# Attention over pairs of heads as one pipeline with the residual rows in DRAM, and other stage borders, in a one-core graph-and-attention network

## The chip, the core and the metric
The kernel runs on one core of a Trainium2 chip. The core's engines work side by side, each through its own list of instructions, and order is kept by semaphores: PE (TensorE, matmuls; PEld is its weight load), DVE (VectorE), ACT (ScalarE), POOL (GpSimd) and SP (SyncE, which here issues nearly all DMAs). The metric is the device time of one execution in microseconds (us). Three runs of the kernel before gave 3285.94 to 3287.14 us, with a median of 3286.45.

## The reference
Two layers act on `x` [1250, 768] (1250 graph nodes, 12 heads of 64). What the change touches is the softmax attention of layer 1, and the borders of several other stages:

```python
def _attention(x, qkv_w, qkv_b, proj_w, proj_b):
    qkv = (x @ qkv_w + qkv_b).reshape(B, N, 3, HEADS, hd).transpose(2, 0, 3, 1, 4)
    q, k, v = (qkv[0], qkv[1], qkv[2])
    attn = jax.nn.softmax(jnp.einsum('bhnd,bhmd->bhnm', q, k) * hd ** (-0.5), axis=-1)
    o = jnp.einsum('bhnm,bhmd->bhnd', attn, v).transpose(0, 2, 1, 3).reshape(B, N, C)
    return o @ proj_w + proj_b
...
x = x + _attention(_layer_norm(x, ln1_g, ln1_b), qkv_w, qkv_b, proj_w, proj_b)
xn = _layer_norm(x, ln2_g, ln2_b).reshape(B * N, C)
x = x + _moe_mlp(xn, ...)
```

Ahead of it stand, in order: a graph attention whose edges are counted into a 1250 x 1250 matrix (`counts_T`), an attention without softmax (`mix0`, elu+1 of q and k, divided by the row sums), a dense feed-forward, a graph convolution (`gcn`) and a second linear attention (`mix1`). Behind it stands a mixture of experts (MoE).

## The kernel before
The 1250 rows lie as 10 tiles of 125 partitions (`TT` = 125, `NT` = 10), or transposed with 768 features as 6 tiles of 128. Wide matmuls go in three `CHUNKS` of 418, 416 and 416 columns. Every stage is a block: each engine has a list written out by hand, all engines meet at the block's end, and GpSimd then clears the semaphores of the stage before (`new_stage`). Nothing crosses a block's end except what is already in flight.

**stage_attention** (L1604) loops over 6 pairs of heads (`KT`). Per pair PE projects q (L1703) and k (L1707) over all rows, then v by tiles of rows (`project_v`, L1714), two tiles ahead of the sampled scores of head 0 (`sample`, L1728). A sample is one 125 x 418 block of raw scores whose maximum DVE takes (`most`, L1869); 30 of them per head give the maximum of each row, which PE turns (`turn_maxima`, L1733) and DVE writes into extra rows of `q_b` (`shift`, L1875), so that the later scores come out of PE already lowered. The samples use banks 6 and 7 in turn, and each waits for DVE to have read the one two before. Then come 20 steps (10 key tiles for each of two heads): PE makes the scores of the next step (`scores`, L1745 and L1746, one matmul of the high parts and one of the low parts of each chunk), ACT takes the exponent into `att_prob` (L1821), and PE multiplies with v (`weigh`, L1756), which has an f32 matmul of two passes for each chunk. The 30 samples of head 1 stand inside the first steps, four to a step. ACT copies each head's sums out (`take`, L1814), and DVE takes the reciprocal of 64 x 1250 denominators (L1880) and multiplies (L1882). q, k and v of a pair have one buffer, so that the next pair's projection begins when the last step is over. POOL copies q into `q_b` (L1694).

**stage_rows** (L270) is the projection back to rows with its residual and layer norm. At `att_proj` it holds the residual rows `z_rows` and `x_rows` in SBUF. PE waits for the gate weights (L410) and DVE for gain and offset (L527) before anything else.

**stage_adjacency** (L66) counts edges, loads `x_rows` (L125) and leaves `counts_T`. **stage_gat_project** (L548) stores `counts_T` to DRAM (L588) and waits for that at its end (L592), since mix0 uses the same memory. **stage_mix0** (L914) loops over 6 pairs with a reciprocal of the whole width (L1067) at each pair's end. **stage_gat_attend** (L702) loads `u_wide` and `v_wide` as rows broadcast to 125 partitions (L749). It already has the other form of reciprocal: one row of denominators is gathered into 20 x 125 (L759), inverted there (L851), stored to DRAM and loaded back broadcast (L764).

## Time and profile before
| stage | from (us) | what bounds it there |
|---|---|---|
| adjacency, layer norm | 0 | PE and DVE |
| gat_project | 346 | chain, then the DMA of `counts_T`; its first matmul at 351.5, end at 400.7 |
| mix0 | 401 | PE |
| mix0_proj | 725 | PE |
| gat_rows, gat_attend | 810 | DVE |
| ln1, ffn0 | 1200 | chain, PE |
| gcn | 1360 | PE |
| mix1, mix1_proj | 1587 | PE |
| attention | 2063 | PE; first matmul 2076.0, first scores 2133.4, last product 2856.1 |
| att_proj | 2867 | PE |
| MoE | 2990 | PE |

The profiled execution took 3285.61 us in all. Its span, from the first to the last instruction, is 3283.7 us, with a mean granted TensorE clock of 0.940 of full speed. Over the span PE is busy 86%, DVE 57%, ACT 24%, POOL 3%; the DMA engines move 39 GB/s on average. A stage begins where SP issues its first DMA or an engine its first instruction, and its bound is read from which engine is busy in it and which waits.

### The profile page before, as it was taken

The numbers are of one execution on the slowest core, as the hardware profiler recorded it, in microseconds if no ns is written. First come the engines' busy times: TensorE is split into PE (matmuls) and PEld (weight loads), VectorE is DVE, ScalarE is ACT, GpSimd is POOL, SyncE is SP. The second block draws the span as 40 slices with busy tenths as digits, with TensorE's granted clock in tenths as the row PEclk, the third lists the DMA queues.
The fourth block names the chain that finished last, engine by engine and source line by source line (L and its number), as shares of the span: only waits on it lengthen the run. The fifth ranks groups of instructions, "written<-read, shape, count | busy, mean of one in ns | idle before, by whom it ended". The sixth has DMA issues, their size and how long they took to land. (4 is left out here: it accounts for less than half of the span.)

```text
span 3283.7 us, 34811 instructions
## 1 busy us (share of the span) xinstructions
PE 2808.9 (86%) x10948; PEld 1845.0 (56%) x10949; DVE 1859.4 (57%) x3035; ACT 775.9 (24%) x1346; POOL 102.0 (3%) x109
## 2 busy tenths in 40 slices
PE   6887499978788866899999968699998999795998
PEld 4555376755334344555677755466666666554665
DVE  7887289972899962810064646445446455454222
ACT  0112211110556631110011115132332322300121
POOL 0000000000000000000000000100000000000222
PEclk9999699989899977999999979899999999996999
DMA  1000211111111101000100010100000000026632
GB/s 51 0 0 0 100 38 59 40 59 75 58 62 51 49 8 34 34 0 0 32 21 27 16 34 1 31 1 15 0 15 15 0 15 0 17 90 223 174 82 47
DMA packets 89351, 129.30 MB, mean 39 GB/s; under 512 B 15890, under 2 KB 68072, under 8 KB 88905
## 3 DMA queue, kind: packets, MB, share of 16 engines
q1 hardware_dynamic: 83235, 110.11, 9.9%
q0 software_dynamic: 6048, 18.31, 2.6%
q8 instruction: 40, 0.66, 0.1%
q14 instruction: 28, 0.23, 0.0%
HBM read 106.44 MB, written 24.83 MB: 40 GB/s over the span
## 5 line engine op out<-in xcount | busy, mean ns | idle before, releaser
L893 PE MATMUL bank<-gat_ring,ft_one 125*128 125x418 f32 x720 | 279.0, 528 | 69.9 <-DVE gat_ring L843 69.9
L1756 PE MATMUL bank<-att_prob,att_v 125*128 125x418 f32 x720 | 286.0, 513 | 2.7 <-ACT att_raw L1814 2.7
L1869 DVE TENSOR_REDUCE att_top<-bank 125x1 f32<-125x418 f32 x360 | 203.4, 589 | 143.2 <-PE bank L1728 138.6
L1821 ACT ACTIVATE att_prob<-bank 125x418 f32<-125x418 f32 x360 | 162.5, 521 | 418.4 <-PE bank L1746 418.3
L893 PEld LDWEIGHTS bank<-gat_ring,ft_one 125*128 125x128 f32 x720 | 130.1, 191 | 216.8 <-issue 109.2
L253 PE MATMUL bank<-y_mem,hot_dst 125*125 x1125 | 215.9, 345 | 35.9 <-DVE y_mem L201 31.7
L253 PEld LDWEIGHTS bank<-y_mem,hot_dst 125*125 x1125 | 154.0, 137 | 96.9 <-issue 56.4
L1036 DVE CUSTOM_DVE_ANT_0 counts_T<-a_wide,no_edge 125x1250 bf16<-125x1250 f32 x120 | 174.9, 1458 | 54.2 <-DMA a_wide<-a_rows_dram 35.2
L201 DVE TENSOR_SCALAR y_mem<-node_ids,edge_cols 125x1250 f16 x375 | 203.5, 543 | 0.0
L1880 DVE RECIPROCAL att_inv<-att_raw 64x1250 f32<-64x1250 f32 x12 | 95.5, 7959 | 174.6 <-ACT att_raw L1814 174.6
L806 ACT ACTIVATE gat_ring<-gat_ring,a_cols 125x1250 f32<-125x1250 f32 x120 | 159.3, 1335 | 131.6 <-DVE gat_ring L838 130.8
L838 DVE SCALAR_TENSOR_TENSOR gat_ring<-v_wide,a_shift,u_wide 125x1250 f32<-125x1250 f32 x120 | 180.1, 1502 | 14.6 <-DMA v_wide<-uv_rows_dram 14.6
L387 PE MATMUL bank<-mix_proj_w,o_T 128*125 128x384 f32 x480 | 161.5, 499 | 19.0 <-DMA mix_proj_w<-in_L_mix_w_proj_dram 15.0
L1745 PE MATMUL bank<-att_q_a,att_k_a 128*125 128x418 f32 x360 | 167.0, 464 | 9.5 <-DVE att_q_b L1875 9.5
L1728 PE MATMUL bank<-att_k_a,att_q_a 128*125 128x418 f32 x360 | 145.3, 447 | 34.3 <-DVE att_top L1869 34.0
L843 DVE SCALAR_TENSOR_TENSOR gat_ring<-gat_ring,counts_T 125x1250 f32<-125x1250 f32 x120 | 173.5, 1446 | 0.2 <-ACT gat_ring L806 0.2
L1756 PEld LDWEIGHTS bank<-att_prob,att_v 125*128 125x128 f32 x720 | 136.0, 190 | 56.6 <-issue 56.0
L1512 PE MATMUL bank<-mix_w,y_mem 128*125 128x256 f32 x720 | 159.6, 381 | 0.0
L993 PE MATMUL bank<-counts_T,y_mem 128*125 128x256 f32 x720 | 156.4, 379 | 0.0
L993 PEld LDWEIGHTS bank<-counts_T,y_mem 128*125 128x125 f32 x720 | 135.2, 188 | 21.8 <-issue 1.9
L1512 PEld LDWEIGHTS bank<-mix_w,y_mem 128*125 128x125 f32 x720 | 134.6, 189 | 21.2 <-issue 1.9
L387 PEld LDWEIGHTS bank<-mix_proj_w,o_T 128*125 128x125 f32 x480 | 91.9, 193 | 85.8 <-DMA mix_proj_w<-in_L_mix_w_proj_dram 15.7
(391 smaller groups left out, 4143.2 us busy)
## 6 DMA issues: line engine op xcount, KB each, us to landing
moe_w<-in_L_ffn_w_dram SPq DMA_DIRECT2D x16, 1152.0 KB, 14.6
a_wide<-a_rows_dram SPq DMA_DIRECT2D x12, 610.4 KB
u_wide<-uv_rows_dram SPq DMA_DIRECT2D x12, 610.4 KB
v_wide<-uv_rows_dram SPq DMA_DIRECT2D x12, 610.4 KB
counts_T<-in_L_mix_w_qkv_dram SPq DMA_DIRECT2D x18, 384.0 KB, 4.3
mix_w<-in_L_mix_W_qkv_dram SPq DMA_DIRECT2D x18, 384.0 KB, 3.4
att_w<-in_L_ffn_qkv_w_dram SPq DMA_DIRECT2D x18, 384.0 KB, 4.3
counts_dram<-counts_T SPq DMA_DIRECT2D x1, 6103.5 KB
```

Source lines behind the costliest of these rows:

```text
L201: op = dve.tensor_scalar(hot_src[:, bass.ds(slot, 1), e].squeeze(1), node_ids16[:, :], edge_cols[:, 0, e, bass.ds(t, 1)], None, ALU.is_equal)
L253: op = pe.matmul(ps[n][0:TT, 0:w], hot_dst[:, bass.ds(slot, 1), e].squeeze(1), hot_src[:, bass.ds(slot, 1), e, c0:c0 + w].squeeze(1), star ...
L387: op = pe.matmul(ps[2 * (t % 2) + h][0:TT, 0:HALF], linear["src"][:, k, cols], w_sb[:, k, part], start=(k == 0), stop=(k == kt - 1))
L838: dve.scalar_tensor_tensor(out=ring[:, i % SLOTS], in0=v_wide[:, h], scalar=g.a1_shift[:, j, bass.ds(2 * p + h, 1)], in1=u_wide[:, h], op0 ...
L843: dve.scalar_tensor_tensor(out=ring[:, i % SLOTS], in0=ring[:, i % SLOTS], scalar=1.0, in1=g.counts_T[:, i % NT], op0=ALU.min, op1=ALU.mul ...
L893: op = pe.matmul(ps[3 * h + n][:, 0:w], ft_one[:, h, j], ring[:, i % SLOTS, c0:c0 + w], start=(j == 0), stop=(j == NT - 1))
L993: op = pe.matmul(ps[3 + t // 2][0:TT, (t % 2) * 256:(t % 2) * 256 + 256], src[:, kk, t * TT:(t + 1) * TT], w[:, kk, 1:3, :], start=(kk == ...
L1036: dve.tensor_tensor_reduce(masked[:, :], a1_wide[:, h], g.no_edge[:, b], 1.0, -BIG, ALU.subtract, ALU.max, pair_max[:, b, h:h + 1]).then_i ...
L1512: op = pe.matmul(ps[KV_BANKS[b]][0:TT, (t % 2) * 256:(t % 2) * 256 + 256], src[:, kk, t * TT:(t + 1) * TT], w[:, kk, 1:3, :], start=(kk == ...
L1745: pe.matmul(ps[3 + n][0:TT, 0:wd], k_a[:, h, j * TT:(j + 1) * TT], q_a[:, h, c0:c0 + wd], start=True, stop=False)
L1756: op = pe.matmul(ps[n][:, 0:wd], v[:, j, h:h + 2], prob[:, i % 2, c0:c0 + wd], start=(j == 0), stop=(j == NT - 1))
L1869: dve.tensor_reduce(top[:, s % MC // NC, s % NC:s % NC + 1], ps[6 + s % 2][0:TT, 0:wd], AX_X, ALU.max).then_inc(reduced, 1)
```

## The change
It has four parts.

1. Attention becomes one pipeline. q, k, v and their low parts get a second buffer, placed where `z_rows` (`y_mem`) and `x_rows` lay. These two are stored to DRAM at the stage's start (`parked`). Projection, samples and turns of the next pair become "side items", each one bank wide (banks 6 and 7 in turn), put between the products of the current pair. The loop over pairs is written out. POOL's copy into `q_b` becomes two more ACT instructions per chunk, and the reciprocal goes by the gathered form. PE no longer waits for POOL's fills before the first projection.
2. `att_proj` loads the parked rows back, tile by tile, and waits per tile. The waits for gate weights, gain and offset move to their first use.
3. `counts_T` is stored to DRAM at the end of the adjacency stage; the wait for it stays where it was. mix0 takes the gathered reciprocal, carried into the next pair, and gets `a1_wide` of a head as soon as that head's maxima are done. gat_attend loads head 1's rows after DVE has begun on head 0's.
4. DMAs over 125 partitions are split in 112 and 13 (`SPRAY`).

```diff
+SPRAY = ((0, 112), (112, TT))
...
+                    sp.dma_start(g.x_rows[p0:p1, :, :], x.rearrange("(t p) f -> p t f", p=TT)[p0:p1]).then_inc(x_loaded, 16)
+                sp.wait_ge(kept, NT + 1)
+                for p0, p1 in SPRAY:
+                    sp.dma_start(g.counts_dram[p0:p1], g.counts_T[p0:p1, :, :]).then_inc(g.spilled, 16)
+                sp.wait_ge(x_loaded, 32)
...
+                for t in range(NT):
+                    for n, (to, rows_of) in enumerate(parked):
+                        for p0, p1 in SPRAY:
+                            sp.dma_start(to[p0:p1, t], rows_of[p0:p1, t]).then_inc(unparked[n][t], 16)
...
                 def gates(t):
+                    if t == 0:
+                        pe.wait_ge(gate_loaded, 16)
                     pe.wait_ge(kept, t + 1)
                     for k in range(KT):
...
-                if gate is not None:
-                    pe.wait_ge(gate_loaded, 16)
...
+                        if t == 0:
+                            dve.wait_ge(gb_loaded, 64)
...
                     for wide_t, o in ((u_wide, 0), (v_wide, H)):
-                        sp.dma_start(wide_t[:, h], g.uv_dram[bass.ds(p * 2 + h + o, 1), :].partition_broadcast(TT)).then_inc(uv_loaded[h], 16)
+                        for p0, p1 in ((0, 112), (112, TT)):
+                            sp.dma_start(wide_t[p0:p1, h], g.uv_dram[bass.ds(p * 2 + h + o, 1), :].partition_broadcast(p1 - p0)).then_inc(uv_loaded[h], 16)
...
-                for h in range(2):
-                    load_uv(0, h)
+                load_uv(0, 0)
+                sp.wait_ge(high_s, 1)
+                load_uv(0, 1)
...
+                def spread(q):
+                    sp.wait_ge(taken, 3 * q + 4)
+                    for h in range(2):
+                        sp.dma_start(few[NT * h:NT * (h + 1), :], den[64 * h:64 * h + 1, :]).then_inc(gathered, 16)
+                    sp.wait_ge(inv_s, q + 1)
+                    sp.dma_start(inv_dram, few[:, :]).then_inc(inv_stored, 16)
+                    sp.wait_ge(inv_stored, 16 * q + 16)
+                    for h in range(2):
+                        sp.dma_start(den[64 * h:64 * h + 64, :],
+                                     inv_dram[NT * h:NT * (h + 1), :].rearrange("(o b) n -> o (b n)", o=1).partition_broadcast(64)).then_inc(inv_loaded, 16)
...
-                        sp.wait_ge(maxed, n2 * p + 1)
-                        sp.dma_start(a1_wide[:, h], g.a1_dram[bass.ds(2 * p + h, 1), :].partition_broadcast(TT)).then_inc(wide_s[h], 16)
+                        if q is not None:
+                            sp.wait_ge(maxed, n2 * q + NT * (h + 1) + 1)
+                        for p0, p1 in ((0, 112), (112, TT)):
+                            sp.dma_start(a1_wide[p0:p1, h], g.a1_dram[bass.ds(2 * p + h, 1), :].partition_broadcast(p1 - p0)).then_inc(wide_s[h], 16)
...
+                def invert(q):
+                    dve.wait_ge(gathered, 32 * q + 32)
+                    dve.reciprocal(few[:, :], few[:, :]).then_inc(inv_s, 1)
+                def norm(q):
+                    dve.wait_ge(inv_loaded, 32 * q + 32)
+                    oq = o_T[:, bass.ds(q, 1), :].squeeze(1)
+                    dve.tensor_tensor(oq, oq, den[:, :], ALU.mult).then_inc(done, 1)
...
-                    for n, (c0, wd) in enumerate(CHUNKS):
-                        dve.wait_ge(taken, 3 * p + n + 2)
-                        dve.reciprocal(inv[:, c0:c0 + wd], inv[:, c0:c0 + wd]).then_inc(inv_s, 1)
-                    for n, (c0, wd) in enumerate(CHUNKS):
-                        dve.wait_ge(inv_s, 3 * p + n + 1)
-                        op = dve.tensor_tensor(o_T[:, bass.ds(p, 1), c0:c0 + wd].squeeze(1), q_low[:, c0:c0 + wd], inv[:, c0:c0 + wd], ALU.mult)
-                    op.then_inc(done, 1)
...
+    def of_pair(r):
+        return [("q", n, 0) for n in range(NC)] + [("k", n, 0) for n in range(NC)] + [("v", b, 0) for b in range(3)]
+    def maxima(h):
+        return [("max", h, s) for s in range(MC)] + [("turn", h, 0)]
+    def first_items():
+        made, sampled = of_pair(0), maxima(0)
+        items = made[0:6]
+        for b in range(3):
+            items += sampled[10 * b:10 * b + 10] + made[6 + b:7 + b]
+        return items + sampled[MC:]
+    def items(r, i):
+        own_max = maxima(1)
+        if i < 7:
+            return [(r,) + x for x in own_max[4 * i:4 * i + 4]]
+        if i == 7:
+            return [(r,) + x for x in own_max[28:30]]
+        later = [] if r + 1 == KT else [(r + 1,) + x for x in of_pair(r + 1)]
+        if i == 8:
+            return [(r,) + own_max[MC]] + later[0:1]
+        if i < 13:
+            return later[2 * i - 17:2 * i - 15]
+        if r + 1 == KT or i == 19:
+            return []
+        if i < 18:
+            return [(r + 1,) + x for x in maxima(0)[6 * i - 78:6 * i - 72]]
+        return [(r + 1,) + maxima(0)[MC]]
+    number = {}
...
+        q_a = [g.sb(c, "att_q_a0", [P, 2, N], F32R), nc.alloc_sbuf_tensor_at("att_q_a1", [P, 2, N], F32R, offset=spare[0])]
...
+        k_b = [g.sb(c, "att_k_b0", [P, 2, N], F32R), nc.alloc_sbuf_tensor_at("att_k_b1", [P, 2, N], F32R, offset=spare[1])]
+        v = [g.sb(c, "att_v0", [TT, NT, 3, 64], F32), nc.alloc_sbuf_tensor_at("att_v1", [TT, NT, 3, 64], F32, offset=spare[1] + 8 * N + 16)]
...
+                def load_w(r):
+                    if r >= 1:
+                        sp.wait_ge(side_made, number[(r - 1, "v", 2, 0)] + 1)
+                    for n in range(3):
+                        sp.dma_start(w[:, :, n], w_qkv.rearrange("(k f) (n m) -> f k n m", f=P, n=3)[:, :, n, r * P:(r + 1) * P]).then_inc(loaded[n], 16)
+                def spread(a):
+                    h = a % 2
+                    sp.wait_ge(taken, NC * (a + 1))
+                    sp.dma_start(den_few[:, h, :], raw[other[h].start:other[h].start + 1, h, :]).then_inc(gathered, 16)
+                    sp.wait_ge(inv_s, a + 1)
+                    sp.dma_start(inv_dram[NT * h:NT * (h + 1), :], den_few[:, h, :]).then_inc(inv_stored, 16)
+                    sp.wait_ge(inv_stored, 16 * (a + 1))
+                    sp.dma_start(den[own[h], :], inv_dram[NT * h:NT * (h + 1), :].rearrange("(o b) n -> o (b n)", o=1).partition_broadcast(64)).then_inc(inv_loaded, 16)
...
+                for to, rows in parked:
+                    for p0, p1 in SPRAY:
+                        sp.dma_start(to[p0:p1], rows[p0:p1]).then_inc(parked_s, 16)
+                load_w(1)
+                for r in range(KT):
+                    if r >= 1:
+                        spread(2 * r - 1)
+                    spread(2 * r)
+                    if r + 2 < KT:
+                        load_w(r + 2)
+                spread(2 * KT - 1)
...
+                def side(r, kind, a, b):
+                    s = number[(r, kind, a, b)]
+                    bank = ps[6 + s % 2]
+                    if s >= 2:
+                        pe.wait_ge(side_free, s - 1)
+                    if kind in ("q", "k"):
+                        n = ("q", "k").index(kind)
+                        c0, wd = CHUNKS[a]
+                        if a == 0:
+                            pe.wait_ge(loaded[n], 16 * r + 16)
+                        for kk in range(KT):
+                            op = pe.matmul(bank[:, 0:wd], w[:, kk, n], src[:, kk, c0:c0 + wd], start=(kk == 0), stop=(kk == KT - 1))
+                    elif kind == "v":
+                        t0, t1 = THIRDS[a]
+                        if a == 0:
+                            pe.wait_ge(loaded[2], 16 * r + 16)
...
+                    elif kind == "max":
+                        t, n = b // NC, b % NC
+                        c0, wd = CHUNKS[n]
+                        if a == 0 and b == 0:
+                            pe.wait_ge(side_free, number[(r, "k", NC - 1, 0)] + 1)
+                        op = pe.matmul(bank[0:TT, 0:wd], q_a[r % 2][:, a, t * TT:(t + 1) * TT], k_a[r % 2][:, a, c0:c0 + wd],
+                                       start=True, stop=True)
+                    else:
+                        pe.wait_ge(maxed, 2 * r + a + 1)
+                        op = pe.matmul(bank[0:NT, 0:TT], neg_top[:, :], g.ident[0:TT, 0:TT], start=True, stop=True)
...
+                def weigh(r, i, n):
+                    h, j = i // NT, i % NT
+                    c0, wd = CHUNKS[n]
+                    pe.wait_ge(exped, NC * (STEPS * r + i) + n + 1)
+                    if j == 0 and 2 * r + h >= 1:
+                        pe.wait_ge(taken, NC * (2 * r + h - 1) + n + 1)
+                    if i == 0:
+                        pe.wait_ge(side_free, number[(r, "v", 2, 0)] + 1)
+                    op = pe.matmul(ps[n][:, 0:wd], v[r % 2][:, j, h:h + 2], prob[:, i % 2, c0:c0 + wd], start=(j == 0), stop=(j == NT - 1))
+                    if n == NC - 1:
+                        op.then_inc(summed, 1)
...
+                        elif r + 1 < KT:
+                            scores(r + 1, 0)
+                        todo = items(r, i)
                         for n in range(NC):
...
+                            for x in todo[len(todo) * n // NC:len(todo) * (n + 1) // NC]:
+                                side(*x)
...
+                    for to in ((q_a, q_b) if kind == "q" else (k_a,)):
+                        for h in range(2):
+                            op = act.activation(to[r % 2][own[h], h, c0:c0 + wd], bank[own[h], 0:wd], ACT.Identity,
+                                                bias=bias_qk[own[h], n, r:r + 1])
+                    op.then_inc(high_s, 1)
...
+                        if i == 3 and r >= 1:
+                            invert(2 * r - 1)
+                        if i == 6 and r >= 1:
+                            norm(2 * r - 1)
+                        if i == 12:
+                            invert(2 * r)
+                        if i == 14:
+                            norm(2 * r)
+                        for x in items(r, i):
+                            side(*x)
```

Two places on the engines' lists follow. On PE, in the attention stage, this stood in a pair behind the k projection (L1714 is v, L1728 a sample of head 0), with no product near it:

```order
L1727 REGISTER_ALU
L1728 MATMUL bank<-att_k_a,att_q_a 125x418
L1727 REGISTER_ALU
L1728 MATMUL bank<-att_k_a,att_q_a 125x416 x2
L1714 MATMUL bank<-att_w,zn_T 125x128 x6
L1727 REGISTER_ALU
L1728 MATMUL bank<-att_k_a,att_q_a 125x418
L1727 REGISTER_ALU
L1728 MATMUL bank<-att_k_a,att_q_a 125x416
L1727 REGISTER_ALU
L1728 MATMUL bank<-att_k_a,att_q_a 125x416
L1714 MATMUL bank<-att_w,zn_T 125x128 x6
```

Now this is step 9 of the first pair (L1873 is the product, L1861 and L1862 the scores of the next step, L1830 a chunk of the next pair's projection):

```order
L1873 MATMUL bank<-att_prob,att_v 128x418
L1830 MATMUL bank<-zn_T,att_w 128x416 x6
L1873 MATMUL bank<-att_prob,att_v 128x416
L1830 MATMUL bank<-zn_T,att_w 128x416 x6
L1873 MATMUL bank<-att_prob,att_v 128x416
L1861 MATMUL bank<-att_q_a,att_k_a 125x418
L1862 MATMUL bank<-att_q_b,att_k_b 125x418
L1861 MATMUL bank<-att_q_a,att_k_a 125x416
L1862 MATMUL bank<-att_q_b,att_k_b 125x416
L1861 MATMUL bank<-att_q_a,att_k_a 125x416
L1862 MATMUL bank<-att_q_b,att_k_b 125x416
```

The projection has moved from ahead of the steps to between their products. v and the samples of the next pair's head 0 moved likewise, into steps 11 to 17, six samples to a step from step 13 on.

On SP, at the start of att_proj, this stood behind the projection's six weight loads:

```order
L344 DMA att_proj_bias_wide<-in_L_ffn_proj_b_dram 125x768
L346 DMA att_proj_wg<-in_L_ffn_gate_w_dram 128x6x8
L352 DMA att_proj_gb_rows<-in_L_ffn_ln_g_dram 125x768
L352 DMA att_proj_gb_rows<-in_L_ffn_ln_b_dram 125x768
L360 DMA moe_y_dram<-att_proj_flat 112x768
L360 DMA moe_y_dram<-att_proj_flat 13x768
```

Now 40 reload rows (L357) stand in their place. The last of them and what follows them:

```order
L357 DMA x_rows<-parked_x_dram 13x768
L359 DMA att_proj_wg<-in_L_ffn_gate_w_dram 128x6x8
L366 DMA att_proj_gb_rows<-in_L_ffn_ln_g_dram 112x768
L366 DMA att_proj_gb_rows<-in_L_ffn_ln_g_dram 13x768
L366 DMA att_proj_gb_rows<-in_L_ffn_ln_b_dram 112x768
L366 DMA att_proj_gb_rows<-in_L_ffn_ln_b_dram 13x768
L375 DMA moe_y_dram<-att_proj_flat 112x768
```

The gate weights, gain and offset (L359, L366) are now queued behind both tensors, 20 x 384 KB.

## Rows read from the trace of the kernel before
**Rows 1.** The windows by stage: length; busy PE, PEld, DVE, ACT, POOL; clock; DMA share; GB/s.
```profile
407.00:728.00 321.00, 289.79 (x1128) 212.42 (x1128) 282.60 (x420) 44.87 (x89) 0.00 (x0) 0.97 0.14 44
...
2065.00:2870.00 805.00, 728.14 (x2976) 496.52 (x2976) 404.46 (x534) 230.11 (x475) 24.57 (x21) 0.97 0.04 10
...
2870.00:2990.00 120.00, 103.72 (x420) 63.54 (x420) 67.54 (x110) 12.11 (x40) 0.00 (x0) 0.91 0.28 90
```

**Rows 2.** The timeline of PE in the attention stage: start, duration, what, idle before.
```profile
2075.97 14.26 PE L910 MATMUL bank<-zn_T,att_w 128*128 128x418 f32 x36 [15.77 <-POOL att_block_mask L1687]
...
2207.27 12.77 PE L910 MATMUL bank<-zn_T,att_w 128*128 128x418 f32 x36
...
2232.47 2.78 PE L1714 MATMUL bank<-att_w,zn_T 128*125 128x128 f32 x24
...
2263.22 0.68 PE L1745 MATMUL bank<-att_q_a,att_k_a 128*125 128x418 f32 x1 [1.59 <-DVE att_q_b L1875]
...
2290.06 0.67 PE L1745 MATMUL bank<-att_q_a,att_k_a 128*125 128x418 f32 x1
...
2294.14 0.68 PE L1745 MATMUL bank<-att_q_a,att_k_a 128*125 128x418 f32 x1
...
2301.52 0.68 PE L1745 MATMUL bank<-att_q_a,att_k_a 128*125 128x418 f32 x1
...
2304.77 0.67 PE L1745 MATMUL bank<-att_q_a,att_k_a 128*125 128x418 f32 x1
...
2337.06 8.22 PE L910 MATMUL bank<-zn_T,att_w 128*128 128x418 f32 x23
```

**Rows 3.** The windows around the end of the sampling phase of the second pair.
```profile
2257.90:2263.20 5.30, 2.20 (x6) 0.85 (x7) 4.61 (x8) 0.00 (x0) 0.00 (x0) 0.99 0.72 203
...
2263.20:2266.60 3.40, 3.38 (x10) 3.25 (x11) 0.00 (x0) 1.79 (x4) 0.00 (x0) 0.51 0.18 49
```

**Rows 4.** The groups by line: busy us, mean ns of one, idle before and its releaser.
```profile
L1869 DVE TENSOR_REDUCE att_top<-bank 125x1 f32<-125x418 f32 x360 | 203.4, 589 | 143.2 <-PE bank L1728 138.6
...
L1839 DVE SCALAR_TENSOR_TENSOR att_q_a<-bank,att_bias_qk,att_q_a 64x416 fp32r<-64x416 f32 (+1 forms) x36 | 23.4, 650 | 71.1 <-ACT att_q_a L1795 70.7
...
L1882 DVE TENSOR_TENSOR o_T<-att_raw,att_inv 64x1250 f32 x12 | 17.5, 1456 | 1.8
...
L1795 ACT ACTIVATE att_q_a<-bank,att_bias_qk 64x416 fp32r<-64x416 f32 (+1 forms) x36 | 21.7, 603 | 0.5
```

**Rows 5.** The waits of the DMA queue's own engine: total us, times, longest.
```profile
SPq L592 <- DMA counts_dram<-counts_T: 21.9, 1, 21.9
```

**Rows 6.** The windows of a 125-partition transfer and of 112-partition ones.
```profile
352.00:375.00 23.00, 20.67 (x141) 19.47 (x141) 6.84 (x53) 8.72 (x20) 0.00 (x0) 0.78 0.31 131
...
2897.50:2898.50 1.00, 1.00 (x8) 0.83 (x7) 0.68 (x2) 0.00 (x0) 0.00 (x0) 1.00 0.95 283
```

**Rows 7.** The timeline at the end of the adjacency stage and of the start of gat_attend.
```profile
315.72 1.35 ACT L221 ACTIVATE no_edge<-staged,far 125x1250 f32 x1
...
830.19 4.38 DVE L838 SCALAR_TENSOR_TENSOR gat_ring<-v_wide,a_shift,u_wide 125x1250 f32<-125x1250 f32 x3 [14.58 <-DMA v_wide<-uv_rows_dram]
```

**Rows 8.** The timeline of att_proj, and of the first GpSimd work behind it.
```profile
2867.43 2.81 SPq L343 DMA_DIRECT2D att_proj_w<-in_L_ffn_proj_w_dram  x6
...
2879.78 18.00 PE L387 MATMUL bank<-att_proj_w,o_T 128*125 128x384 f32 x48 [23.67 <-DMA att_proj_wg<-in_L_ffn_gate_w_dram]
...
2897.62 0.81 PE L398 MATMUL bank<-ident,att_proj_flat 125*128 125x125 f32 x6
...
2993.51 0.15 POOL L2032 MEMSET moe_lower<- 125x64 f32 x1 [246.75 <-issue]
```

**Rows 9.** The timeline at the end of gat_attend and of the attention stage.
```profile
1186.25 0.51 ACT L794 ACTIVATE gat_agg<-bank 64x416 f32<-64x416 f32 x1
...
1196.16 1.46 DVE L855 TENSOR_TENSOR gat_agg<-gat_agg,gat_den 128x1250 f32<-128x1250 f32 x1 [6.31 <-DMA gat_den<-gat_inv_dram]
...
2857.59 7.96 DVE L1880 RECIPROCAL att_inv<-att_raw 64x1250 f32<-64x1250 f32 x1 [22.40 <-ACT att_raw L1814]
```

463 lines of the change are left out of this document (219 added, 244 removed).

## The prediction, made before the changed kernel was run
> **What bounds the kernel now.** I read the stages first [rows 1]: in attention PE is busy 728 of 805 us while DVE has 404 and ACT 230, so PE is the bound and 77 us of its idle time are all that a better order can return. In mix0 PE has 290 of 321 us, DVE 283: two engines near the bound. Then the timeline of one attention pair on PE [rows 2]: q and k take 25.2 us (2207.27 to 2232.47), v and the samples of head 0 30.75 us (to 2263.22), the 20 steps 73.84 us (to 2337.06); a pair is 129.8 us. In the sampling phase the groups by line [rows 4] show who is late: DVE idles 143.2 us ahead of its 360 maxima, 138.6 of it for PE's samples of head 0, and PE in turn waits for DVE to free the bank. At the phase's end the granted clock goes from .99 to .51 after 5.3 us in which PE works 2.2 [rows 3]. Last come the borders: SP waits 21.9 us for `counts_T` [rows 5], the first projected tile of att_proj starts at 2879.78 after 23.67 us idle [rows 8], gat_attend's DVE waits 14.58 us for broadcast rows [rows 7].
>
> All sums are made against the profiled execution of 3285.61 us (span 3283.7 and 1.9 around it); the median of the runs is 0.84 above it.
>
> **Part 3, counts_T.** The store of 6.25 MB moves from 350.5 to the end of the adjacency stage, where the last conversion of the tile ends at 317.1 [rows 7]. Over 125 partitions it moves 131 GB/s with 5 of 16 engines' share (.31); stores of 112 and 13 partitions show .95 and 283 GB/s [rows 6]. By the second rate it takes 22 us and is over near 339, ahead of gat_project's small loads (346): the wait of 21.9 us goes, and nothing else in that stage waits for a DMA at its end. If it keeps the old rate it ends near 364, the small loads and the first matmul slip by some 13 us, and 9 remain. I take **−21.9** (−9 to −21.9).
>
> The Trainium skill has this in *DMA: Bandwidth & Descriptors*, "Why a DMA increments its semaphore by 16 and not by 1": the number of engines is the largest one up to 16 that divides the partitions, 5 for 125, 16 for 112. The trace agrees with the 5, since .31 is 5 of 16 [rows 6]; the same page's "Rules for kernel authors" says of two transfers to disjoint partition halves "Don't bother — they serialize". That speaks against the split, and is weighed as a rival below.
>
> **Part 3, gat_attend.** DVE starts at 830.19 on rows issued from 818; four broadcasts of 0.625 MB, 2.5 MB in all, stand ahead of it. Now only two do, at the faster rate: 4.4 us and about 2 of latency, start near 824: **−6** (0 to −8).
>
> **Part 3, mix0.** The reciprocals that leave DVE hide behind PE, which has 290 of 321 us [rows 1]. What is left of DVE must still follow PE, and the last pair's gathered form comes out like attention's end (below). I take **0** (−12 to +3). The bias loads of ffn0_down and other borders give under a microsecond: **−0.5**.
>
> **Attention, the steady pair.** The items of the next pair now stand between the products. A step with four samples takes 4.08 us (2290.06 to 2294.14), one without 3.25 (2301.52 to 2304.77) [rows 2]: a sample costs PE 0.2 us wherever it stands. So head 0's samples cost 30 × 0.2 = 6.2, v 12.6 as before (120 matmuls, of which 24 take 2.78 with the emptying of the array [rows 2], some 2.5 in a row), together 18.8 of the old 30.75: 12 us come back. The half-speed stretch, 3.4 us of PE [rows 3], gives 1.7 when the clock stays up. From that go back:
> - Steps 13 to 17 hold six samples on two banks; DVE needs 0.589 each [rows 4], 3.5 us, and with a bank's round trip a bit over what PE needs for the step (3.25 + 1.2): 0.5 × 5 = 2.5.
> - The product with the reciprocal, 1.456 us on DVE [rows 4], stands among those samples in step 14: 1.4. The one in step 6 has fewer samples and hides.
> - The turn of the maxima before `scores(r+1, 0)`: DVE must write the shift; 1.0.
> - At step 10 ACT drains q (four instructions of 0.603 [rows 4]) ahead of the copies of head 0's sums: 1.2.
>
> A pair is then 129.8 − 13.7 + 6.1 = 122.2, **−7.6** for each of the five borders between pairs; as bounds, no give-back (116) and twice the give-back (128). k's drains (0.650 for each half of a chunk on DVE [rows 4]) are one to a step of 3.7 us and hide. The DMA chain of the gathered reciprocal takes under 7 us and has some 12 us from step 3 to 6 and 8 to 10 between steps 12 and 14; if it is late in the latter, DVE stands behind `norm` and PE behind the samples, up to 2 us a pair, inside the range.
>
> **Attention, its ends.** Head: PE waited 15.77 us for POOL's last fill until 2075.97 [rows 2]; now it waits for the weights only, near 2069. But then the items of the first pair go one bank at a time: q and k 27.7, k's last drain 3.8, three groups of ten samples with DVE as bound 17.4, v 12.6 behind them and not beside, turn and shift 5.3 [rows 3], and 4.5 lost at half clock. First scores at 2140.3, against 2133.4: +6.9; I take **+6**. The last pair has head 1's samples but no next pair: **−1.9** against 73.84. Tail: the reciprocal of the full width starts at 2857.59 and the stage is over by 2867.43 [rows 8, 9], 9.8 us. gat_attend shows the gathered form, 1186.76 to 1197.62 [rows 9], 10.9: **+1**. The parked store, 7.68 MB, is done near 2095 and first needed gone when the second pair's q is written, about 2170: hidden. ACT's two new copies per chunk and POOL's loss of them hide, as ACT has 230 of 805 us [rows 1]. Attention in all: 5 × (−7.6) + 6 − 1.9 + 1 = **−32.9** (−18 to −48).
>
> **Part 2, att_proj.** SP issues weights (2.36 MB), bias (.38), then 40 reloads (7.68 MB), and only then the gate weights, gain and offset (.8). All of this is queued in that order, 11.2 MB. PE's first projections need only the weights, 7 to 8 us, so they start about where they did or earlier. But the first turn back (now 2897.62, 30.2 us after the stage's start [rows 8]) waits for DVE's normalised tile, which needs gain and offset. At 283 GB/s [rows 6] 11.2 MB take 39.6 us; the weights move faster per byte, so 36 to 40. The first turn back comes near +38: **+8** (+3 to +25). The later tiles have their rows long before and PE its usual pace. SP's issues cost 0.43 us each, 17 us for 40, and don't bind. If the loads shared their bandwidth with nothing they could do better than 283; if each 13-partition piece runs at a lower rate, worse.
>
> In "Queues, rings and completion order" of the same page the Trainium skill says that each DMA engine takes its descriptors in ring order. The wait for the gate weights in the profile of before [rows 8] can't show it, and no run here does yet; if instead the small loads overtook, the +8 would be about 0.
>
> **Clears.** Twenty more semaphores are cleared by POOL ahead of the MoE stage's fills, whose first starts at 2993.51 [rows 8]; at some 0.075 us each: **+1.5**.
>
> **Sum.** −21.9 − 6 + 0 − 0.5 − 32.9 + 8 + 1.5 = −51.8. 3285.61 − 51.8 = 3233.8, and with 0.84 to the median 3234.7: **3235 us**.
>
> **Rivals.**
> - *Late reload.* If 112 and 13 partitions from DRAM run at 200 GB/s rather than 283, the gain and offset land near +55 and the term is +25: 3252. For it: 20 separate loads into many partitions; against it: 283 in a stretch with small stores. 12%.
> - *PE alone bounds the pair.* DVE's 404 us of 805 [rows 1] leave it slack in any step of average fill; then the give-backs (6.1 × 5) vanish: 3204. Against it: six samples want 3.5 us of DVE in a step of 4.5, ahead of the product's 1.456. 8%.
> - *The spill holds up gat_project.* At 131 GB/s the term is −9: 3248. 5%.
> - *The split doesn't help.* Both parts run one after the other at 131 GB/s: the reload takes 85 us, +58 in place of +8; gat_attend gives 0, the spill −9. 3235 + 50 + 6 + 13 = 3304, slower. Against it the .95 share in rows 6, where each store is split in the same way. 2%. This is what the page's "don't bother" would mean here.
> - *The side items stall PE.* Slower: 9 projections, 60 samples and 2 turns, 71 items a pair, share two banks, and each waits for an engine that may itself stand behind a DMA or a drain. The kernel is slower than before once an item costs more than 51.8 / 5 / 71 = 0.15 us beyond my count. At 0.24 us (a fifth of the 1.2 to 1.6 us of a round trip between engines, as the 1.59 idle before 2263.22 [rows 2]), 17 us a pair: 3320. For it: ACT's and DVE's lists are in strict order, and a late `norm` blocks samples. Against it: a step with four samples costs just 0.83 more than one without. 5%.
> - *The forecast*, attention within its own bounds: 3219 to 3250. 66%. The last 2% lie near no change, from a mix of such losses.
>
> The range is **3210 to 3262**: it holds the forecast with nearly all of its spread, the late reload, the late spill and a part of the faster rival. A measurement of this kernel can tell about 0.2%, 6.6 us, from no change. Faster by more: 0.91 (forecast, late reload, PE alone, late spill); within: 0.02 (the rest); slower: 0.07 (the split and the stall).
>
> **What would show it.** From one pair's first product to the next one's 122 us, with the clock near 1.0 all through; 128 or more says that the give-backs are larger, and the idle time before PE's side items names who. SP's wait of 21.9 us gone, with the DMA share above .9 from 317 on. In att_proj the first turn back 38 us after the stage's start, released by the chain behind gain and offset. The first scores near 2140 less what the earlier stages gave. The prediction is wrong if PE's idle time in attention stays above 50 us, or if the reload runs well below 283 GB/s.

## The result, and the profile after it

The changed kernel took 3240.59 us (median of 4 runs, 3238.92 to 3241.75) against 3286.8 of the kernel before on the same chip: 0.9856 of its time, with a 95% interval of 0.9839 to 0.9873. The profiled execution took 3241.3 us with a span of 3239.2. The forecast was 3235, so the sum was right to 6 us; two of its terms were off by more than that, attention by 7.1 us one way and att_proj by 8.7 the other. One execution in all of this, one of four of the experiment with the reload over 125 partitions, took 13635.59 us and is left out; what held it up is not known.

The stages, each from its first DMA on SP to that of the next, in the two profiled executions:

| stage | before | after | change | forecast |
|---|---|---|---|---|
| adjacency, layer norm | 347.1 | 347.1 | 0.0 | 0 |
| gat_project | 53.7 | 33.0 | -20.7 | -21.9 |
| mix0 | 323.9 | 326.7 | +2.9 | 0 |
| mix0_proj, gat_rows | 93.4 | 93.7 | +0.3 | 0 |
| gat_attend, ln1 | 425.3 | 421.4 | -3.9 | -6 |
| ffn0, gcn, mix1, mix1_proj | 819.3 | 819.9 | +0.6 | -0.5 |
| attention | 804.8 | 764.7 | -40.0 | -32.9 |
| att_proj | 123.3 | 140.0 | +16.7 | +8 |
| MoE | 292.9 | 292.8 | -0.2 | +1.5 |

Stages that no edit touches move between executions (adjacency from 344.4 to 348.8 us, gcn from 218.7 to 222.0 over the profiles of this study, att_proj from 140.0 to 142.7 in those that leave it as it is in the changed kernel), so a stage is read against its own start. Changes are taken from the times before rounding. Of the attention stage's timeline on PE (start, duration, what, idle before it), in order of time, with one row of DVE:

```profile
2045.96 28.12 PE L1830 MATMUL bank<-zn_T,att_w 128*128 128x418 f32 x72 [6.72 <-DMA att_w<-in_L_ffn_qkv_w_dram]
...
2077.59 0.61 PE L1844 MATMUL bank<-att_k_a,att_q_a 128*125 128x418 f32 x2 [3.52 <-DVE att_k_b L1958]
...
2084.29 7.64 PE L1837 MATMUL bank<-att_w,zn_T 128*125 128x128 f32 x48 [0.18 <-DVE att_top L1974]
...
2118.87 0.46 PE L1861 MATMUL bank<-att_q_a,att_k_a 128*125 128x418 f32 x1 [1.69 <-DVE att_q_b L1982]
...
2237.72 0.46 PE L1861 MATMUL bank<-att_q_a,att_k_a 128*125 128x418 f32 x1 [0.72 <-DVE att_q_b L1982]
...
2295.44 0.94 PE L1873 MATMUL bank<-att_prob,att_v 125*128 125x418 f32 x2 [1.34 <-ACT att_raw L1924]
...
2334.26 0.67 PE L1861 MATMUL bank<-att_q_a,att_k_a 128*125 128x418 f32 x1
...
2334.84 1.44 DVE L1992 TENSOR_TENSOR o_T<-att_raw,att_den 64x1250 f32<-64x1250 f32 x1
...
2339.15 0.67 PE L1861 MATMUL bank<-att_q_a,att_k_a 128*125 128x418 f32 x1
...
2343.95 0.68 PE L1861 MATMUL bank<-att_q_a,att_k_a 128*125 128x418 f32 x1
...
2358.46 0.46 PE L1861 MATMUL bank<-att_q_a,att_k_a 128*125 128x418 f32 x1 [0.65 <-DVE att_q_b L1982]
...
2720.64 0.46 PE L1861 MATMUL bank<-att_q_a,att_k_a 128*125 128x418 f32 x1 [0.65 <-DVE att_q_b L1982]
```

PE now starts 4.2 us after the stage's start (2041.72) instead of 13.3 [rows 2]. The first scores of the pairs (L1861) stand at 2118.87, 2237.72, 2358.46 and, for the last, 2720.64: a pair takes 120.7 us, before 129.8 [rows 2]. The three rows of L1861 from 2334.26 on begin steps of six samples: 4.89 us for the one in which DVE also makes the product (the row at 2334.84), 4.80 without it. The windows of the same kernel (length; busy PE, PEld, DVE, ACT, POOL; clock; DMA share; GB/s):

```profile
317.00:339.00 22.00, 12.16 (x49) 9.05 (x49) 18.03 (x46) 10.80 (x26) 0.00 (x0) 0.50 0.76 248
...
2045.96:2118.87 72.91, 64.10 (x225) 40.91 (x225) 30.22 (x53) 12.13 (x19) 15.93 (x15) 0.80 0.38 121
...
2237.70:2358.40 120.70, 118.52 (x496) 81.52 (x496) 52.96 (x89) 40.06 (x84) 0.00 (x0) 1.00 0.06 16
...
2808.00:2850.00 42.00, 18.77 (x48) 10.42 (x48) 6.16 (x11) 0.29 (x1) 0.00 (x0) 0.70 0.93 265
```

The first holds most of the early store of `counts_T`. SP issued it at 315.57 (L132), 1.4 us before this window opens, and between 338 and 341 the DMA share is 0.02; over 315.57 to 338 the same view gives 279 GB/s at a share of .85, so the store took 22.4 us. The second is the attention stage's head, the third a steady pair, in which PE is busy 118.5 of 120.7 us. The fourth is att_proj with its reloads. The windows of the kernel before for the head and for a pair:

```profile
2075.97:2133.40 57.43, 49.23 (x225) 32.47 (x225) 29.83 (x53) 8.51 (x13) 2.44 (x2) 0.98 0.07 20
...
2207.27:2337.06 129.79, 121.13 (x498) 82.71 (x497) 67.41 (x89) 38.15 (x79) 2.45 (x2) 0.99 0.03 10
```

In the pair PE's idle time went from 8.7 to 2.2 us and its busy time from 121.1 to 118.5. In the head the same 225 matmuls cost 64.1 us of PE instead of 49.2, at a clock of .80 instead of .98. Over the whole attention stage PE's idle time went from 76.6 to 35.8 us; the prediction had named 50 as the bound above which it would be wrong.

Then att_proj of the changed kernel, from SP's issues, PE and DVE:

```profile
2806.43 2.74 SPq L351 DMA_DIRECT2D att_proj_w<-in_L_ffn_proj_w_dram  x6
...
2809.59 18.77 PE L402 MATMUL bank<-att_proj_w,o_T 128*125 128x384 f32 x48 [14.15 <-DMA att_proj_w<-in_L_ffn_proj_w_dram]
...
2832.19 8.26 SPq L366 DMA_DIRECT2D att_proj_gb_rows<-in_L_ffn_ln_g_dram  x2
...
2848.73 0.96 DVE L536 TENSOR_TENSOR att_proj_flat<-att_proj_flat,att_proj_gb_rows 125x768 f32<-125x768 f32 x1 [23.64 <-DMA att_proj_gb_rows<-in_L_ffn_ln_b_dram]
...
2850.74 1.51 PE L413 MATMUL bank<-ident,att_proj_flat 125*128 125x125 f32 x6 [22.38 <-DVE att_proj_flat L538]
...
2852.04 10.21 PE L402 MATMUL bank<-att_proj_w,o_T 128*125 128x384 f32 x24
...
2946.43 0.28 SPq L2125 DMA_DIRECT2D moe_rows<-moe_logits_dram  x1
```

The first projection starts 3.2 us after the stage's start, 9 us earlier than before [rows 8]. Gain and offset are there at 2848.7, 42.3 us after the start, as the last of 11.2 MB, and the first turn back follows at +44.3, where it stood at +30.2.

### The profile page after: what moved, and what is told of

Its sections match the earlier page's. It is cut to its first block and busy times, and to the rows that moved or that the text cites. A ratio compares the mean times of both kernels' runs of the same rounds, so it can differ in the third digit from the quotient of the medians.

```text
span 3239.2 us, 33562 instructions
## 1 busy us (share of the span) xinstructions
PE 2814.4 (87%) x10948; PEld 1851.3 (57%) x10949; DVE 1732.5 (53%) x3011; ACT 782.3 (24%) x1372; POOL 94.7 (3%) x104
## 5 line engine op out<-in xcount | busy, mean ns | idle before, releaser
L1873 PE MATMUL bank<-att_prob,att_v 125*128 125x418 f32 x720 | 306.1, 515 | 6.7 <-ACT att_raw L1924 6.7
L402 PE MATMUL bank<-mix_proj_w,o_T 128*125 128x384 f32 x480 | 161.3, 498 | 21.8 <-DMA mix_proj_w<-in_L_mix_w_proj_dram 17.7
L1844 PE MATMUL bank<-att_k_a,att_q_a 128*125 128x418 f32 x360 | 165.7, 505 | 8.0 <-DVE att_k_b L1958 3.5
L1861 PE MATMUL bank<-att_q_a,att_k_a 128*125 128x418 f32 x360 | 163.9, 455 | 5.6 <-DVE att_q_b L1982 5.6
L1830 PE MATMUL bank<-zn_T,att_w 128*128 128x416 f32 (+1 forms) x432 | 159.0, 519 | 6.7 <-DMA att_w<-in_L_ffn_qkv_w_dram 6.7
L1873 PEld LDWEIGHTS bank<-att_prob,att_v 125*128 125x128 f32 x720 | 134.1, 190 | 42.5 <-issue 31.5
```

The costliest lines, as they stand in the source:

```text
L402: op = pe.matmul(ps[2 * (t % 2) + h][0:TT, 0:HALF], linear["src"][:, k, cols], w_sb[:, k, part], start=(k == 0), stop=(k == kt - 1))
L1844: op = pe.matmul(bank[0:TT, 0:wd], q_a[r % 2][:, a, t * TT:(t + 1) * TT], k_a[r % 2][:, a, c0:c0 + wd], start=True, stop=True)
L1873: op = pe.matmul(ps[n][:, 0:wd], v[r % 2][:, j, h:h + 2], prob[:, i % 2, c0:c0 + wd], start=(j == 0), stop=(j == NT - 1))
```

## The experiments

All kernels but the last are the changed one with one edit, and their times stand beside its 3240.6. The number behind a time is its share of the time of the kernel before on the same chip, with a 95% interval. The kernel before took 3286.8 us on the chip of the result and 3288.1 to 3289.8 on the chips of the experiments, so a difference of up to 3 us from 3240.6 says nothing by itself; there the stages decide.

**Small loads first.** 

```diff
-                for t in range(NT):
-                    for n, (to, rows_of) in enumerate(parked):
-                        for p0, p1 in SPRAY:
-                            sp.dma_start(to[p0:p1, t], rows_of[p0:p1, t]).then_inc(unparked[n][t], 16)
                 if gate is not None:
                     sp.dma_start(wg[:, :, :], gate[0].rearrange("(k f) e -> f k e", f=P)).then_inc(gate_loaded, 16)
...
                             sp.dma_start(gb_rows[p0:p1, i], part.rearrange("(o m) -> o m", o=1).partition_broadcast(p1 - p0)).then_inc(gb_loaded, 16)
+                for t in range(NT):
+                    for n, (to, rows_of) in enumerate(parked):
+                        for p0, p1 in SPRAY:
+                            sp.dma_start(to[p0:p1, t], rows_of[p0:p1, t]).then_inc(unparked[n][t], 16)
```

> Gate weights, gain and offset of att_proj are issued ahead of the 40 reloads; the rest is the changed kernel (3240.6). Theory: the first turn back comes 44.3 us after the stage's start only because gain and offset land last. Ahead of the reloads, 3.5 MB at 265 to 283 GB/s, they are there at +16, tile 0 of the rows at +18, DVE's chain takes 8: first turn back near +27, the stage 17 us shorter, 3223. Rival: the queue's total of 11.2 MB or PE's clock after the wait decides, and the order of the loads changes little: first turn back beyond +38, 3235 to 3240.

Measured: 3217.51 us, 0.9787 [0.9771, 0.9804]. Four rows of its att_proj's timeline (SP's first issue, PE's first projection, DVE's first work, the first turn back), and a window:

```profile
2805.18 2.74 SPq L351 DMA_DIRECT2D att_proj_w<-in_L_ffn_proj_w_dram  x6
...
2808.30 18.81 PE L402 MATMUL bank<-att_proj_w,o_T 128*125 128x384 f32 x48 [13.99 <-DMA att_proj_w<-in_L_ffn_proj_w_dram]
...
2821.55 0.96 DVE L484 TENSOR_TENSOR y_mem<-y_mem,att_proj_bias_wide 125x768 f32<-125x768 f32 x1 [16.64 <-DMA y_mem<-parked_z_dram]
...
2829.15 0.86 PE L413 MATMUL bank<-ident,att_proj_flat 125*128 125x125 f32 x6 [2.04 <-DVE att_proj_flat L538]
...
2808.00:2826.00 18.00, 17.70 (x46) 10.08 (x47) 4.07 (x7) 0.17 (x1) 0.00 (x0) 0.82 1.02 293
```

The first turn back came 24.0 us after the stage's start, not 44.3, and the stage took 116.5 us instead of 140.0. The DMAs were as busy as ever (1.02 of the engines, 293 GB/s): the same bytes went in another order. The theory stands, and the loss was larger than the 17 us that I had given it. The first turn is now also 6.2 us earlier than in the kernel before (24.0 against 30.2): this much of PE's earlier start the late gain and offset had hidden.

**Reload over 125 partitions.**

```diff
-                        for p0, p1 in SPRAY:
-                            sp.dma_start(to[p0:p1, t], rows_of[p0:p1, t]).then_inc(unparked[n][t], 16)
+                        sp.dma_start(to[:, t], rows_of[:, t]).then_inc(unparked[n][t], 32)
```

> The reloads of att_proj are made over 125 partitions in one DMA each instead of 112 and 13; the rest is the changed kernel (3240.6). Theory: they then move 131 GB/s as the store of counts_T did before; 7.68 MB take 59 us instead of about 28, gain and offset land near +73, the kernel is 25 to 35 us slower, 3265 to 3275. Rival, two transfers to disjoint partitions serialize and the split brings nothing: 3240 and the same DMA share as with the split.

Measured: 3273.16 us (the median of three executions), 0.9950 [0.9930, 0.9970]. One row of PE's timeline and one window:

```profile
2883.75 1.51 PE L412 MATMUL bank<-ident,att_proj_flat 125*128 125x125 f32 x6 [54.59 <-DVE att_proj_flat L537]
...
2812.00:2870.00 58.00, 17.16 (x47) 9.41 (x45) 4.92 (x9) 0.29 (x1) 0.00 (x0) 0.65 0.38 144
```

The share is .38 instead of .93 and the rate 144 GB/s instead of 265; where only reloads run, from 2825 to 2865, it is .32 and 127 GB/s. The first turn back waits 54.6 us. The stage takes 172.7 us instead of 140.0, so the split is worth 33 us here. The rival is out. In *DMA: Bandwidth & Descriptors*, "Rules for kernel authors", the Trainium skill gives its rule against two transfers to disjoint partitions for halves that each use all 16 DMA engines; by the share, the whole of 125 partitions uses 5 of them here. The same page's way of choosing the number of engines ("Why a DMA increments its semaphore by 16 and not by 1": 5 for 125 partitions) agrees with the .32.

**Spill over 125 partitions.**

```diff
-                for p0, p1 in SPRAY:
-                    sp.dma_start(g.counts_dram[p0:p1], g.counts_T[p0:p1, :, :]).then_inc(g.spilled, 16)
+                sp.dma_start(g.counts_dram, g.counts_T[:, :, :]).then_inc(g.spilled, 32)
```

> The early store of counts_T is one DMA over 125 partitions instead of 112 and 13; the rest is the changed kernel (3240.6). Theory: it moves 131 GB/s with 5 engines, ends at 364 instead of about 339, and the small loads of gat_project (issued 347 to 350) stand behind it on those engines: its first matmul slips by some 13 us, 3252 to 3255. Rival: the small loads pass it, its end at 364 lies ahead of the wait for it at 379, and nothing changes: 3240.

Measured: 3257.26 us, 0.9899 [0.9883, 0.9916]:

```profile
317.00:347.00 30.00, 15.11 (x60) 11.23 (x60) 19.90 (x50) 12.82 (x31) 0.32 (x2) 0.50 0.32 134
...
365.35 0.48 PE L614 MATMUL bank<-ident,gat_w_rows 128*128 128x128 f32 x1 [22.48 <-DMA gat_attn_rows<-in_L_gnn_attn_r_dram]
```

gat_project's first matmul is released at 365.35 instead of 351.61, and the stage takes 46.7 us instead of 33.0. The store runs until 364 (a share of .30 from 347 to 364, .00 behind it), and the small loads issued at 347 to 350 are there only then: they stood behind it, as gain and offset do in att_proj.

**v ahead of its samples in the head.**

```diff
-            items += sampled[10 * b:10 * b + 10] + made[6 + b:7 + b]
+            items += made[6 + b:7 + b] + sampled[10 * b:10 * b + 10]
```

> In the first pair of attention each group of v stands ahead of its ten samples instead of behind them; the rest is the changed kernel (3240.6). Theory: PE's idle 3.5 us behind k lets the granted clock fall to .72, and it costs the rest of the head some 10 us; with v in that gap the clock stays near 1.0 and the kernel gains 3.5 + 8 to 10, 3227 to 3229. Rival: it is the groups of ten samples, in which PE waits for the bank, that hold the clock down; then only the gap goes, -3.5, 3237, and the clock of the head stays below .85.

Measured: 3236.48 us, 0.9839 [0.9823, 0.9856]:

```profile
2047.27:2113.33 66.06, 59.29 (x225) 37.23 (x225) 29.99 (x53) 12.13 (x19) 15.92 (x15) 0.86 0.45 149
...
2075.21 5.40 PE L1837 MATMUL bank<-att_w,zn_T 128*125 128x128 f32 x48
...
2113.33 0.71 PE L1861 MATMUL bank<-att_q_a,att_k_a 128*125 128x418 f32 x1 [1.61 <-DVE att_q_b L1982]
```

The gap of 3.5 us behind k is gone and the first group of v runs at full speed (5.40 us for 48 matmuls, 7.64 before the edit), but the clock over the head rises to .86 only; later groups are slow again. 6.9 us are gained up to the first scores, and 1.5 lost again behind them, where the scores still run at the lower clock (0.55 against 0.35 us). The time is the rival's (3237), the clock just above its bound of .85: the gap was one cause, and what holds the clock down behind it remains. That it is the groups of ten samples is the next experiment's question.

**v in fifths.** v of the first pair in five items of two tiles, each ahead of six samples.

```diff
+    def parts(r):
+        return THIRDS if r else tuple((t, t + 2) for t in range(0, NT, 2))
...
-        for b in range(3):
-            items += sampled[10 * b:10 * b + 10] + made[6 + b:7 + b]
+        for b in range(5):
+            items += made[6 + b:7 + b] + sampled[6 * b:6 * b + 6]
...
-                        t0, t1 = THIRDS[a]
+                        t0, t1 = parts(r)[a]
```

> In the first pair v comes in five items of two tiles, each followed by six samples, instead of three items behind ten samples each; the rest is the changed kernel (3240.6). Theory: in the head it is long rows of samples, in which PE waits for DVE behind each, that lower the granted clock (.79 in the changed kernel, .97 in the kernel before, where v lay between the samples tile by tile). Finer mixing raises it to .9 or more: first scores 58 to 62 us after PE's start instead of 72.9, kernel 3228 to 3231. Rival: mixing does not matter beyond the gap behind k that v fills; 66 us as with whole groups of v ahead, kernel 3236.

Measured: 3232.97 us, 0.9830 [0.9815, 0.9845]. The windows of the head and of its sampling part:

```profile
2045.62:2108.52 62.90, 55.36 (x224) 33.55 (x225) 30.17 (x55) 12.13 (x19) 15.87 (x15) 0.93 0.49 156
...
2072.00:2112.00 40.00, 32.46 (x168) 22.85 (x167) 23.12 (x43) 4.34 (x7) 7.44 (x7) 0.92 0.13 37
```

The clock of the sampling part is .92, the head 62.9 us instead of 72.9 (before: 57.4). Finer mixing works in the way the theory says, but a little less: the head came out just above its 58 to 62 us, the time above its 3228 to 3231. The attention stage took 756.2 us against 764.7.

**Half of each maximum.** 

```diff
-                        dve.tensor_reduce(top[:, t, n:n + 1], bank[0:TT, 0:wd], AX_X, ALU.max)
+                        dve.tensor_reduce(top[:, t, n:n + 1], bank[0:TT, 0:wd // 2], AX_X, ALU.max)
```

> Each sample's maximum is taken over the first half of its columns only (0.37 us on DVE in place of 0.59), the second half is left out; the rest is the changed kernel (3240.6). Theory: in the head the waits for DVE between samples hold PE's granted clock at .7 to .8; with PE no longer waiting the clock goes up and the head is 8 to 12 us shorter, 3229 to 3233, while the pair period stays at 120.7, since PE bounds the six-sample steps. Rival: DVE binds the six-sample steps too (pair below 119.5, another -6 or more, 3225); or the clock does not follow the waits and only 30 x 0.12 goes, 3237.

Measured: 3220.24 us, 0.9787 [0.9770, 0.9803]. Its head as a window, the gathers of a pair's second head on SP, and the first scores of two steps of six samples on PE:

```profile
2043.90:2109.10 65.20, 56.61 (x224) 36.72 (x224) 23.61 (x53) 12.13 (x19) 15.86 (x15) 0.88 0.42 134
...
2231.88 0.77 SPq L1768 DMA_DIRECT2D att_den_few<-att_raw  x1
...
2350.00 0.77 SPq L1768 DMA_DIRECT2D att_den_few<-att_raw  x1
...
2335.84 0.68 PE L1861 MATMUL bank<-att_q_a,att_k_a 128*125 128x418 f32 x1
...
2340.23 0.68 PE L1861 MATMUL bank<-att_q_a,att_k_a 128*125 128x418 f32 x1
```

The head is 7.7 us shorter, at a clock of .88. But the pair went from 120.7 to 118.1 too, and a step of six samples from 4.80 to 4.39: DVE's time for a sample does bind these steps, by 0.4 each, although PE shows no idle time in them. Five such steps make 2.0 of the 2.6 us; the steps of four samples went from 4.07 to 4.00 and make most of the rest. Head and pairs come to 7.7 + 5 x 2.6 = 20.7 us, beside 20.4 in the time and 19.7 in the stage. The theory's first half held (the head's 7.7 us against 8 to 12), its second fell to the rival.

**Samples spread wider.**

```diff
-        if i < 13:
+        if i < 11:
...
+        raw = [(r + 1,) + x for x in maxima(0)]
+        if i == 11:
+            return later[5:7] + raw[0:2]
+        if i < 14:
+            s = 4 * i - 46
+            return raw[s:s + 2] + later[i - 5:i - 4] + raw[s + 2:s + 4]
         if i < 18:
-            return [(r + 1,) + x for x in maxima(0)[6 * i - 78:6 * i - 72]]
+            return raw[5 * i - 60:5 * i - 55]
```

(`raw` are the next pair's 30 samples and turn of head 0.)

> The samples of the next pair stand four to a step beside v in steps 12 and 13, two in step 11, and five to a step in steps 14 to 17, instead of six to a step in 13 to 17; the rest is the changed kernel (3240.6). Theory: a step of six samples takes 4.81 us where PE's own work is 4.45, since DVE's 0.59 a sample and the two banks bind; with five or fewer PE binds: 1.8 us a pair less, pair period 118.9, kernel 3231.6. Rival: each sample costs PE a fixed bank wait wherever it stands; pair period 120.7 as it is, 3240.

Measured: 3240.58 us, 0.9854 [0.9837, 0.9870]. Two steps of five samples on PE, and the gathers on SP:

```profile
2344.06 0.67 PE L1867 MATMUL bank<-att_q_a,att_k_a 128*125 128x418 f32 x1
...
2348.61 0.68 PE L1867 MATMUL bank<-att_q_a,att_k_a 128*125 128x418 f32 x1
...
2242.55 0.77 SPq L1774 DMA_DIRECT2D att_den_few<-att_raw  x1
...
2362.98 0.77 SPq L1774 DMA_DIRECT2D att_den_few<-att_raw  x1
```

A step of five takes 4.55 us where one of six took 4.80; the pair comes to 120.4 instead of 120.7. Against a step without samples (3.24) that is 0.26 us a sample in steps of five and of six, and 0.21 in steps of four. So five to a step, which leaves two samples in some slots between two products, is not few enough, and my 1.8 us per pair shrank to 0.3. What a spread of no more than one sample to a slot would give wasn't tried.

**All side items in one step.**

```diff
-        if i == 8:
-            return [(r,) + own_max[MC]] + later[0:1]
-        if i < 13:
-            return later[2 * i - 17:2 * i - 15]
-        if r + 1 == KT or i == 19:
-            return []
-        if i < 18:
-            return [(r + 1,) + x for x in maxima(0)[6 * i - 78:6 * i - 72]]
-        return [(r + 1,) + maxima(0)[MC]]
+        if i == 8:
+            return [(r,) + own_max[MC]]
+        if r + 1 == KT or i != 18:
+            return []
+        return [(r + 1,) + x for x in first_items()]
```

> Projection, samples and turn of the next pair all stand in step 18, one after the other in the order of the first pair, instead of in steps 8 to 18; the double buffers, the gathered reciprocal and ACT's copies into q_b stay as in the changed kernel (3240.6). Theory: the placing between the products earns the 9.1 us a pair. Without it a pair is 71.3 us of steps, 25.2 of q and k and some 45 of v and samples at the clock of the head (.79), 141 us, 20 more for five pairs: 3335 to 3345. Rival: the gain came from the work taken off DVE and POOL; then the pair stays at or below the 129.8 us of before, at most 3286.

Measured: 3333.93 us, 1.0132 [1.0115, 1.0149]:

```profile
2260.50 0.77 SPq L1764 DMA_DIRECT2D att_den_few<-att_raw  x1
...
2398.88 0.77 SPq L1764 DMA_DIRECT2D att_den_few<-att_raw  x1
```

The pair takes 138.4 us, 17.7 more than with the items between the products and 8.6 more than before the change. Double buffers, the gathered reciprocal and ACT's copies are all in this kernel: what earns the gain is the placing. The items in one block, one bank at a time and with ten samples in a row, are worse than the order of the kernel before; a block mixed as finely as that one wasn't tried, so the 17.7 us are the worth of the placing against this block only.

**mix0's last reciprocal on DVE.**

```diff
-                spread(KT - 1)
...
-                invert(KT - 1)
-                norm(KT - 1)
+                for n, (c0, wd) in enumerate(CHUNKS):
+                    dve.wait_ge(taken, 3 * KT + n - 1)
+                    dve.reciprocal(den[:, c0:c0 + wd], den[:, c0:c0 + wd]).then_inc(inv_s, 1)
+                for n, (c0, wd) in enumerate(CHUNKS):
+                    dve.wait_ge(inv_s, KT + n)
+                    op = dve.tensor_tensor(o_T[:, KT - 1, c0:c0 + wd], o_T[:, KT - 1, c0:c0 + wd], den[:, c0:c0 + wd], ALU.mult)
+                op.then_inc(done, 1)
```

> The last pair of mix0 takes the reciprocal of its denominators over the whole width on DVE, as the kernel before does in every pair, in place of gather, store and broadcast; the rest is the changed kernel (3240.6). Theory: behind the last pair nothing hides the DMA chain of the gathered form, which makes the stage's tail 2.5 us longer than before; with the old form there mix0 ends 2.5 us earlier, 3238.1. Rival: the stage's 2.9 us come from its head (four loads of a1_wide in place of two) and the tail changes nothing: 3240.

Measured: 3238.50 us, 0.9846 [0.9829, 0.9862], which alone can't be told from 0.9856. The stage can: from its first weights to the next stage's, DVE and SP:

```profile
692.68 7.99 DVE L1135 RECIPROCAL counts_T<-counts_T 128x418 f32<-128x418 f32 x3 [0.30 <-DVE a_max L1128]
...
378.31 1.00 SPq L1013 DMA_DIRECT2D counts_T<-in_L_mix_w_qkv_dram  x2
...
702.38 3.09 SPq L351 DMA_DIRECT2D mix_proj_w<-in_L_mix_w_proj_dram  x3
```

324.1 us, against 326.7 with the gathered form (before the change 323.9).

**Four edits together**: small loads first, v in fifths, the wider spread, mix0's last reciprocal.

> Four edits in the changed kernel (3240.6) at once: att_proj's small loads ahead of the reloads (-23), v in fifths in the head (-4 to -12), the samples spread over more steps (-1.5), mix0's last reciprocal on DVE (-2.6). They lie in different stages, so if they add up: 3202 to 3210. If they do not add up, since the clock or a later wait takes it back: 3212 or more.

Measured (5 runs): 3204.47 us, 0.9742 [0.9729, 0.9755]. The edits add up in the time: the single ones gave 23.1, 7.6, 0.0 and 2.1 us, 32.8 together, and this one 36, with the 3 us between chips in each. Stage by stage it isn't shown: in the profiled execution, at 3210.67 us the slowest of the five, attention took 757.9 us and att_proj 119.7, against 756.2 and 116.5 with one edit alone; the 3.2 us of att_proj are little more than what it varies by. This version beats both kernels, by 84 us the kernel before and by 36 the changed one.

## Why the prediction was right, and where its steps were off

The sum is right in part by luck: the terms missed by +1.2 (counts_T), +2.1 (gat_attend), +2.9 (mix0), +1.3 (the other borders), -7.1 (attention), +8.7 (att_proj) and -1.7 us (clears), and these largely cancel. The four largest terms had their direction right; the others were put at 1.5 us or less.

**counts_T** (-21.9, measured -20.7): mechanism, rate and place as told. The store ran from 315.57 to 338 at 279 GB/s, where I had 283, and was done before the small loads; its share of .85 is below the .9 that I had named as a sign. What is left of the 21.9 is SP's wait of 1.6 us at the stage's end, for the store of `a_rows`. The bound of 13 us for a slow store that holds the small loads up was measured at 13.7.

**gat_attend** (-6, measured -3.9). The rows of mix0's end and of this stage's start in the changed kernel:

```profile
694.89 1.56 SPq L1002 DMA_DIRECT2D mix_den_few<-counts_T  x2
...
706.78 1.33 SPq L351 DMA_DIRECT2D mix_proj_w<-in_L_mix_w_proj_dram  x3
...
800.44 0.77 SPq L767 DMA_DIRECT2D u_wide<-uv_rows_dram  x2
...
807.56 4.38 DVE L857 SCALAR_TENSOR_TENSOR gat_ring<-v_wide,a_shift,u_wide 125x1250 f32<-125x1250 f32 x3 [9.53 <-DMA v_wide<-uv_rows_dram]
```

DVE starts 7.1 us after the stage's first load, before 12.15 [rows 7]: -5.0, close to what I had. The other 1.1 us came back behind the last pair's gather, ahead of the layer norm. From the gather (1157.62, before 1180.25) to DVE's product are 16.4 us instead of 15.9 [rows 9], the later landing of the broadcast; from there to the layer norm's first instruction 10.4 instead of 9.7, as the last projections ran longer at the lower clock (1.59 and 1.28 us for the second chunk's pairs of matmuls, before 1.31 and 0.86; clock .65 instead of .73 around them). The layer norm itself takes 37.5 us in both.

**mix0** (0, measured +2.9). I let the last pair's gathered form come out like attention's end and then wrote 0. From the gather at 694.89 to the next stage at 706.78 are 11.9 us, in which no engine has other work. With the full-width reciprocal it was 9.98 before and 9.70 in the last-reciprocal experiment, and that one begins while ACT still copies its last sums, 0.5 us ahead of where the gather can begin. Attention's end in the changed kernel starts with one gather on SP, for one head, and the next stage follows at 2806.43:

```profile
2796.84 0.76 SPq L1768 DMA_DIRECT2D att_den_few<-att_raw  x1
```

That is 9.6 us, against 9.8 before, so there the DMA form costs nothing. The failing step is the words "comes out like attention's end": attention has only its last head left there, mix0 has two, with two gathers and two broadcasts. The gather's values are there 2.7 us after its issue instead of 1.9, the broadcast's 5.2 instead of 3.8.

**Attention** (-32.9, measured -40.0).
- *The pair* (-7.6 forecast, -9.1 measured): the give-backs were too high. The product in step 14 costs 0.1 (4.89 against 4.80 us) and not 1.4: DVE sits idle for 1.2 and 0.3 us between the samples of such a step. Six samples in a step cost 0.35 above my 4.45, in five steps 1.8 and not 2.5. The wait for q's drain was 1.34 (1.2), the turn 0.65 (1.0). These make 3.9 in place of 6.1, and with my gains of 12 and 1.7 us the pair would be at 120.0. The gains weren't measured one by one; the measured 120.7 leaves 0.7 us for them and the rest.
- *The first pair* took 118.9 us from scores to scores; it has no predecessor whose sums are taken and normalised in its steps, and that this is the reason is argued, not shown. The five pairs together went from 648.8 to 601.8, -47.0, where I had -38.
- *The head* (+6, measured +6.4: first scores 77.15 us after the stage's start, before 70.7): right in size by wrong terms, so by luck. I gave 4.5 us to the half clock and most to the serial order. The matmuls alone cost 14.9 us more of PE at a clock of .80; with v in fifths, at .93, the head is 10 us shorter with each item still one bank wide.
- *The end*: from the last pair's first scores to the next stage 85.8 us against 85.3; I had -0.9 for it. The gathered form took 0.2 us less than the old one where I had 1 more, and the last pair's steps 0.8 more where I had 1.9 less; no row had shown that 1.9.

**att_proj** (+8, measured +16.7). The place and the mechanism were as forecast, gain and offset behind the parked rows. The size was not: I took 36 to 40 us for their landing and then set the first turn back at +38, as if nothing followed. They landed at +42.3, since 11.2 MB ran at 265 GB/s (in the experiments that keep this order, between +42.3 and +45.1); the last part of the product and the turn add 2.0; and the next tiles' matmuls first ran at the lower clock after PE's 22.4 us of waiting (10.21 us for 24, 8.01 in the tiles behind), in a stage that is 2.6 longer than the later turn explains. So the term that was mis-sized is the landing and what follows it, +38 against +44.3. The rival of a late reload (+25 at 200 GB/s) overstated it. In *DMA: Bandwidth & Descriptors*, "Queues, rings and completion order", the Trainium skill has each DMA engine take its descriptors in ring order. The +42.3 agrees with it, and so does the kernel with the small loads ahead, where DVE's first wait ends at +16.4, for the first parked row, and it has none for the gain.

**Clears** (+1.5, measured -0.2 in the stage):

```profile
2953.61 0.26 DVE L2297 CAST moe_ids_f<-moe_ids_i 125x192 f32<-125x192 int32 x1 [15.18 <-POOL moe_sums L2160]
...
2985.91 1.30 PE L2211 MATMUL bank<-ident,moe_slots 128*128 128x128 f32 x5 [5.28 <-DMA moe_slots<-moe_y_dram,moe_tokens_i]
```

DVE's first work in MoE comes 7.2 us after the stage's start instead of 5.5, the 1.7 us as forecast. The first turn of gathered rows stands at +39.5, before at +39.3: the wait for the gather (5.3 us) was 1.5 shorter. I had not asked what stands behind the chain.

**The rivals.** Late reload: gain and offset did land later than forecast, but at +42.3 and not near +55, and the rate was 265 GB/s and not 200. PE alone as bound: PE is busy 98% of a pair, but the pair takes 120.7 us and not 116, and with DVE's maxima made shorter it takes 118.1, so DVE has a part in it. A split that does not help: refuted by the two kernels without it, which are 33 and 17 us slower. A spill that holds up gat_project: it does at 134 GB/s, and not at the 279 of the split store. Stalled side items: not with this placing; with the items in one block the pair was slower than before, so the danger was real and the order is what avoided it.

## What to carry to other kernels

When a buffer is emptied to DRAM and filled again, look at what is queued behind the refill: 0.8 MB that DVE needed first cost 23 us behind 7.7 MB that it needed tile by tile. Work put between the products of a bound engine is worth its idle time only if each slot holds little enough for the other engines to keep up; the same items in one block lost 93 us. And where a chain through DRAM replaces a slow instruction, compare the two behind the last pass of the loop, where nothing hides the chain: in mix0 it took 11.9 us against 10.0 and cost the stage 2.7, in attention, with one head left, 9.6 against 9.8.

## What the runs showed of the hardware that was not expected

- In the head PE's granted clock decides more than the waits: the same matmuls (225, or 224 in two of the records) took 49.2 us of PE at .98, 64.1 at .80, 59.3 at .86, 55.4 at .93 and 56.6 at .88, by the order of the items and DVE's time alone, while PE's idle time stayed between 6.8 and 8.8 us. Of the two levels, 1.2 and 2.4 GHz, the 48 matmuls of v show both: 5.40 us, and 7.64 in a stretch that has part of each.
- Steps can be bound by another engine with no idle time shown on PE: 4.80 against 4.39 us with half of each maximum. The ends of matmuls are modelled in these profiles, which may hide waits of tenths; no run shows that.
- SP's own issuing can take long behind many DMAs: the two of the gain (L366) took 8.26 us to issue behind the 40 reloads, and 1.92 ahead of them. That a full queue holds SP up is the likely reason, and not shown.
